# Projection weights loaded as eight slabs of 512 KB through three buffers, in place of two planes of 2 MB

### What does this kernel compute?

```python
xn = layernorm(x)
q, k, v = xn @ Wq.T, xn @ Wk.T, xn @ Wv.T
mem  = cumsum(fft(k) * fft(v), axis=-2)           # along the sequence
attn = ifft(mem * conj(fft(q))).real
h = silu(lin(xn, w1)) * lin(xn, w2)               # ternary weights, a scale per output
h = gelu(lin(h, h1)); h = gelu(lin(h, h2))
out = x + attn + lin(h, w3)
```

### What does the change do?

The folded weights lie in HBM by output chunk: `[chunk][row][high/low][128]` in place of `[row][high/low][1024]`. A projection loads them as eight slabs of 512 KB, high and low part together, each ahead of the matmuls of its chunk, in turn into three buffers that lie where the plane of the high parts lay. The matmuls are the same in number, shape and order. The store of the folded weights writes the new layout, in pieces of 128 elements.

```diff
-    wl_scr = {w: scr(f"wl_{w}", [NDIM, 2, NDIM], BF16) for w in "qkv"}
+    wl_scr = {w: scr(f"wl_{w}", [KC, NDIM, 2, 128], BF16) for w in "qkv"}
...
+    SLA = [nc.alloc_sbuf_tensor_at(f"SLA{i}", [128, KC, 2, 128], BF16,
+                                   offset=abase + offsets["WHb"] + 4096 * i)
+           for i in range(3)]
...
                 S.op("gpsimd", lambda h, d=wl_scr[w], dc=dc, half=half, o=fhl: h.dma_start(
-                    out=d[dc * 128:(dc + 1) * 128, :, half * 512:half * 512 + 512],
-                    in_=o[:]),
+                    out=d[4 * half:4 * half + 4, dc * 128:(dc + 1) * 128, :, :]
+                        .rearrange("c d l m -> d l c m"),
+                    in_=o[:].rearrange("d l (c m) -> d l c m", c=4)),
...
         def proj(wname, dstplane):
-            S.op("scalar", lambda h, s=wl_scr[wname]: h.dma_start(
-                out=WH[:], in_=s[:, 0, :].rearrange("(c p) e -> p c e", p=128)),
-                reads=[T(wl_scr[wname])], writes=[T(WH)], dma=True)
-            S.op("scalar", lambda h, s=wl_scr[wname]: h.dma_start(
-                out=WL[:], in_=s[:, 1, :].rearrange("(c p) e -> p c e", p=128)),
-                reads=[T(wl_scr[wname])], writes=[T(WL)], dma=True)
             for rc in range(KC):
+                sl = SLA[rc % 3]
+                S.op("scalar", lambda h, s=wl_scr[wname], rc=rc, d=sl: h.dma_start(
+                    out=d[:], in_=s[rc].rearrange("(c p) l m -> p c l m", p=128)),
+                    reads=[T(wl_scr[wname])], writes=[T(sl)], dma=True)
                 bank = ps[rc % 4]
-                def mm_proj(h, rc=rc, bank=bank):
+                def mm_proj(h, rc=rc, bank=bank, sl=sl):
                     ins = None
-                    for la, lb in ((WH, XNH), (WH, XNL), (WL, XNH)):
+                    for li, lb in ((0, XNH), (0, XNL), (1, XNH)):
                         for kc2 in range(KC):
                             ins = h.matmul(
                                 bank[:, 0:TA],
-                                la[:, kc2, rc * 128:(rc + 1) * 128],
+                                sl[:, kc2, li, :],
                                 lb[:, kc2, :],
...
                 S.op("tensor", mm_proj,
-                     reads=[T(WH), T(WL), T(XNH), T(XNL)], writes=[T(bank)])
+                     reads=[T(sl), T(XNH), T(XNL)], writes=[T(bank)])
                 S.op("scalar", lambda h, rc=rc, bank=bank, d=dstplane: h.copy(
                     d[:, rc, :], bank[:, 0:TA]),
                     reads=[T(bank)], writes=[T(dstplane)])
```

More of the change, by code:

```diff
@@ L469, in mm_proj @@
                                 bank[:, 0:TA],
-                                la[:, kc2, rc * 128:(rc + 1) * 128],
+                                sl[:, kc2, li, :],
                                 lb[:, kc2, :],
-                                start=(la is WH and lb is XNH and kc2 == 0),
-                                stop=(la is WL and kc2 == KC - 1))
+                                start=(li == 0 and lb is XNH and kc2 == 0),
+                                stop=(li == 1 and kc2 == KC - 1))
                     return ins
                 S.op("tensor", mm_proj,
-                     reads=[T(WH), T(WL), T(XNH), T(XNL)], writes=[T(bank)])
+                     reads=[T(sl), T(XNH), T(XNL)], writes=[T(bank)])
                 S.op("scalar", lambda h, rc=rc, bank=bank, d=dstplane: h.copy(
```

### What did one profiled run look like?

One profiled execution on the slowest core, in us unless ns is written; L12 is line 12 of the kernel. 1 busy time (PEld: TensorE's weight loads), 2 busy tenths in 40 slices (PEclk: granted clock), 3 DMA queues, 4 the chain that ended last, 5 costly groups with the idle time before them and its releaser, 6 DMA issues.

```text
span 7658.5 us, 73857 instructions; the slowest of 8 cores (7639.4 to 7658.5 us)
## 1 busy us (share of the span) xinstructions
PE 6165.2 (81%) x31008; PEld 3056.3 (40%) x31008; DVE 936.9 (12%) x1519; ACT 520.6 (7%) x881; POOL 121.0 (2%) x208
## 2 busy tenths in 40 slices
PE   3862300376766699999999999999999999999999
PEld 1322200254555444444444444444444444444444
DVE  2110100022222220000011000002100001100000
ACT  2100000011111000000000000000000000000000
POOL 0000000000000000000000000000000000000000
PEclk6986655688888899999999999999999999999999
DMA  4139888522222223333332333332333333233333
GB/s 136 55 74 138 132 111 111 110 83 83 95 102 95 73 68 79 74 77 77 84 92 72 76 73 77 77 101 75 72 77 72 77 85 92 72 77 77 72 77 88
DMA packets 461653, 659.15 MB, mean 86 GB/s; under 512 B 12048, under 2 KB 388880, under 8 KB 458512
## 3 DMA queue, kind: packets, MB, share of 16 engines
q1 hardware_dynamic: 396112, 423.72, 23.1%
q0 software_dynamic: 15296, 130.04, 10.7%
q10 hardware_dynamic: 49920, 100.67, 4.0%
HBM read 708.91 MB, written 130.02 MB: 110 GB/s over the span
## 4 chain that ended last, share of the span: by engine, by line
PE 75%; DMA 19%; DVE 3%; issue 2%; ACT 1%; ACTq 0%; DVEq 0%; SPq 0%; POOL 0%; POOLq 0%
PE ps L649 46%; PE ps L612 10%; PE ps L468 6%; PE ps L679 6%; PE ps L417 4%; DMA h1b<-h1c 4%; DMA h2b<-h2c 4%; DMA SLW<-w1b 2%; DMA part_scr<-ptc 2%; DMA WLb<-wl_v 1%; DMA WLb<-wl_q 1%; PE ps L562 1%; DMA w2b<-w2c 1%; DMA w3b<-w3c 1%; DMA w1b<-w1c 1%
## 5 line engine op out<-in xcount | busy, mean ns | idle before, releaser
L649 PE MATMUL ps<-GH,SLB 128*128 128x512 bf16 x4096 | 912.1, 381 | 19.3 <-DMA SLB<-h1b 19.3
L649 PE MATMUL ps<-H1H,SLB 128*128 128x512 bf16 x4096 | 911.7, 381 | 10.6 <-DVE H1L L661 10.6
L649 PE MATMUL ps<-GL,SLB 128*128 128x512 bf16 x4096 | 904.9, 379 | 0.0
L649 PE MATMUL ps<-H1L,SLB 128*128 128x512 bf16 x4096 | 904.9, 379 | 0.0
L649 PEld LDWEIGHTS ps<-GH,SLB 128*128 128x128 bf16 x4096 | 402.3, 98 | 509.0 <-issue 31.0
L468 PE MATMUL ps<-XNH,WHb 128*128 128x256 bf16 x1536 | 214.7, 286 | 482.9 <-DMA WLb<-wl_q 227.8
L649 PEld LDWEIGHTS ps<-H1H,SLB 128*128 128x128 bf16 x4096 | 402.0, 98 | 500.0 <-issue 21.5
L649 PEld LDWEIGHTS ps<-H1L,SLB 128*128 128x128 bf16 x4096 | 401.0, 98 | 483.1
L649 PEld LDWEIGHTS ps<-GL,SLB 128*128 128x128 bf16 x4096 | 400.8, 98 | 483.3
L562 PE MATMUL ps<-LH,IM0b 128*128 128x256 bf16 x512 | 85.6, 295 | 614.6 <-DVE ptc L578 593.2
L612 PE MATMUL ps<-XNFH,SLW 128*128 128x512 bf16 x2048 | 497.9, 387 | 97.7 <-DMA SLW<-w1b 69.8
(11 more groups left out here) (108 smaller groups left out, 3092.9 us busy)
## 6 DMA issues: line engine op xcount, KB each, us to landing
h1b<-h1c POOLq DMA_DIRECT2D x16, 2048.0 KB, 18.9
h2b<-h2c POOLq DMA_DIRECT2D x16, 2048.0 KB, 18.4
SLW<-w1b SPq DMA_DIRECT2D x32, 1024.0 KB, 5.4
SLW<-w2b SPq DMA_DIRECT2D x32, 1024.0 KB, 5.4
WHb<-wl_k ACTq DMA_DIRECT2D x8, 2048.0 KB, 13.9
WLb<-wl_k ACTq DMA_DIRECT2D x8, 2048.0 KB, 18.7
WHb<-wl_v ACTq DMA_DIRECT2D x8, 2048.0 KB, 9.0
WLb<-wl_v ACTq DMA_DIRECT2D x8, 2048.0 KB, 13.8
```

The source lines that it names most:

```text
L649: ins = h.matmul(bank[:, 0:TF], sl[:, kc2, :], lb[:, kc2, :], start=first, stop=(lb is inL and kc2 == HC - 1))
```

### How fast was the old version?

| | |
|---|---|
| time, median of 3 runs | 7666.24 us (7662.7 to 7671.63) |
| profiled execution | 7660.06 us, slowest core's span 7658.5 us |
| span of the 8 cores | 7639.4 to 7658.5 us |
| mean granted TensorE clock | 0.902 to 0.905 |
| PE busy | 6165.2 us, 81% |
| DVE / ACT / POOL busy | 936.9 / 520.6 / 121.0 us |

### What happened to the run time?

Run time went up by 10.6%.

| | before | after |
|---|---|---|
| time, median | 7708.88 us (10 runs, 7661.42 at best) | 8492.26 us (8 runs, 8485.21 at best) |
| ratio after / before | | 1.1057, 95% interval 1.1008 to 1.1106 |

The kernel is 10.6% slower, some 824 us between the best runs.

A forecast was written before the change was run, and what follows sets the result against it. It took the casts to bound tile 0 until 1408 us and the projections to be on the chain of seven later tiles. 7666 us plus 924 us for these and 50 us for tile 0 gave 8640 us; forecast 8620 us, 8300 to 8900.

The forecast's parts named there:

- each load after the first: ScalarE program of a projection: load rc+1 is issued only when the matmuls of rc have ended; only k's first load overlaps.
- the bursts of 24 matmuls: Matmuls of one chunk, after gaps of 5 us: mostly slow, 4.4 us, against 2.6 us as a mean without gaps.
- +132 us a tile: Each 256-token tile after tile 0: three projections go from 97 us to 229 us; times seven, +924 us.
- The landing of a slab: Load of 512 KB in short rows of 512 B: estimated at 5 us, where long rows landed in 4.2 us.
- the joints of the cycle: One cycle of a chunk: 0.3 us on top of landing and 24 matmuls, 9.7 us in all.
- The three projections before: k, v and q of a tile before the change: 21 us for k, 14 plus 24 us each for v and q, 97 us.
- the prediction's own sum of 8640 us: Whole kernel: 7666 us before the change plus 974 us; the forecast itself was put at 8620 us.
- tile 0's 24 loads: Before 1408 us: small packets interleave with the bulk casts, last about as long and stretch them, an estimated +50 us.
- The fold's stores in pieces of 256 B: Store of the folded weights: the smaller pieces hide behind the fold's matmuls.
- The strongest way to the other side: Queue runs ahead of the copies, both 14 us waits nearly vanish: about -22 us a tile, 7510 us; faster 0.03.

### Why was the prediction right, and where its terms were off?

The prediction was 8620 us, 8300 to 8900 us, slower with 0.96; measured was 8492 us, 1.1057 times before. It was right in direction and mechanism: it said that each load after the first is issued only when the matmuls of the chunk before have ended, so that landing and matmuls add up.

**The main cause.** The loads of the slabs are issued from ScalarE's instruction stream, each behind the PSUM copy of the chunk before, and that copy waits for the chunk's matmuls. So load and matmuls take turns. A cycle of one chunk was 9.5 us: 4.0 us until the slab has landed, 4.9 us for 24 matmuls, 0.6 us between them. A tile of 256 tokens went from 170.6 to 286.4 us, and seven of them carry the loss. Shown by runs: with the loads issued by SyncE and nothing else changed, the tile takes 131.4 us and the kernel 7408 us, 3.3% faster than before the change; with eight buffers and all loads of a projection ahead of its copies, still on ScalarE, it takes 7533 us. The Trainium skill, "DMA: Bandwidth & Descriptors", section "Anatomy of one DMA — SWDGE (gpsimd) path", says that DMA engines do not wait on semaphores, but the issuing sequencer does so before dispatch. The trace agrees as far as it goes, on another kind of queue: the load was issued 0.07 us after the copy ahead of it started, 5.5 us after the start of the matmuls for which that copy waited. What held the load was not a wait of its own, for its buffer had last been read by the matmuls of three chunks earlier, but the copy's. That wait is an instruction of its own in this kernel; whether a load would be held too where the wait is part of the copy, no run here shows.

**The clock's part.** The prediction had the bursts of 24 matmuls at 4.4 us, since the first 24 after a 14 us gap had taken 4.7 us. They took 4.1 to 5.3 us, 4.9 us in the mean of a projection: runs of 8 matmuls took 1.9 us at 1.2 GHz and 1.04 us at 2.4 GHz, and the granted clock of the projections was 0.67 to 0.70. That this is the clock and what it costs was measured by filling the waits with 36 matmuls a chunk that nothing needs: 2.79 us a burst at clock 1.00, 48 us less for a tile, 8153 us in place of 8490 us for the kernel. That is 41% of the loss of a tile; the rest is the waits themselves. The Trainium skill, "TensorE: Matmul & The Clock Gate", section "Loop structure matters more than you think", names a long DMA wait between matmuls as what makes them run cold; the trace and this run agree for waits of 4.4 us.

**The terms of the sum.** Predicted were +132 us a tile; measured were +118 us (828 us less 3 us, over seven). The landing of a slab was put at 5 us and was 4.0 us: 23 exposed loads, -24 us a tile and -168 us over seven, the largest miss. A load of 512 KB in long rows had landed in 4.2 us before the change, and for the short rows the prediction added 0.8 us that no row gave it. The bursts were half a microsecond longer, +11 us, and the joints of the cycle 0.6 us and not 0.3 us, +7 us, so that two terms on the other side took most of that back, which is luck. The three projections before had taken 98.7 us and not 97 us, -2 us. Missing was a gain of 6 us: before the change the first output stores of the inverse and the stores of the normalised tile shared the DMA engines with a prefetch of 4 MB for k; with 512 KB in flight the stretch from the row broadcast to the next k fell from 40.4 to 34.4 us. The run with eight buffers, which prefetches 4 MB again, has 41.0 us, the one with loads on SyncE and 1.5 MB at most ahead has 33.9 us. With -14 us a tile and the 47 us of tile 0 below, the prediction's own sum of 8640 us comes to 8495 us. Its forecast stood 20 us under that sum, for which it gave no reason.

**Tile 0.** The step "tile 0's 24 loads may last about as long as the casts and stretch them: +50 us" failed. On core 3 the casts ended 4.3 us later than before (1396.7 against 1392.4 us) and the k projection of tile 1 began 2.6 us later. The last cast before, core 3:

```profile
1374.27 18.14 DMA w3b<-w3c
```

Tile 0's projections ended at about 1080 us in place of 800 us and were still hidden by the casts, which took until 1392 us without the change too. Hidden time is not paid twice: only what reaches beyond the casts would have counted.

**What held.** The fold's stores in pieces of 256 B took 3.3 us to land in place of 2.5 us and stayed behind the matmuls. The strongest way to the other side, loads running ahead of the copies so that the kernel ends at 7510 us, is what the loads on SyncE (7408 us) and the eight loads ahead of the copies (7533 us) built; in the changed kernel itself the order of ScalarE's program, with the wait ahead of each copy, rules it out.

### What carries over to other kernels?

Buffers make a prefetch possible, the place of the load in its issuer's program makes it happen: look for what the instruction ahead of each DMA issue waits for. Double or triple buffering whose loads stand behind consumers of the previous step is no buffering. Cutting one large load into pieces that are waited for one by one costs the landing time at each piece, and the lower clock of every short burst of matmuls on top; the same pieces issued ahead make the kernel faster than the large load did (7408 and 7533 us against 7662 us).

### What was not expected of the hardware?

Rows a quarter as long cost little here, some 14% more of the engines' time. ScalarE's queue moved its 100.7 MB in 49,920 packets and 4.0% of 16 engines' span before, and in 199,680 packets and 4.1% after: 98 ns for a packet of 2 KB and 28 ns for one of 512 B (shares times 16 times the span of 7649 and 8543 us, over the packets), so 20.6 and 18 bytes per ns.

Under the casts, a slab of 512 KB came in step with the cast transfers, not with its own size. Timeline of the changed kernel, core 3, the DMA issues of ScalarE and GpSimd alone:

```profile
750.26 0.37 ACTq L462 DMA_DIRECT2D SLA<-wl_v  x1
763.65 0.50 POOL L452 DMA_DIRECT2D h1b<-h1c  x1 [20.17 <-DMA h1b<-h1c]
770.73 0.37 ACTq L462 DMA_DIRECT2D SLA<-wl_v  x1
784.86 0.50 POOL L452 DMA_DIRECT2D h1b<-h1c  x1 [20.71 <-DMA h1b<-h1c]
791.86 0.37 ACTq L462 DMA_DIRECT2D SLA<-wl_v  x1
```

These cycles of a slab took 20 to 21 us, as long as one cast. Of tile 0's cycles most took 18 to 23 us and three took 38 to 40 us, about two casts. Before the change, 4 MB of tile 0 took 61 to 84 us from their issue to the first copy behind them. Why slabs and casts keep step was not tried.
